# Where VectorE releases unused banks, and the first and last steps of a routed block, in a six-layer decoder kernel

## The chip, the cores and the metric

One core of a Trainium2 chip runs the kernel. Its engines work side by side, each on its own list of instructions, and wait for one another through semaphores: TensorE (PE in the rows: matrix products, with PEld for its weight loads), VectorE (DVE), ScalarE (ACT), GpSimd (POOL) and SyncE (SP), which issues the DMAs. The metric is device time in microseconds (us). Before the change the median of 3 runs is 2254.44 us (2253.81 to 2255.13).

## The reference, cut to what matters

The input x has 8 rows (batch entries) of 128 tokens by 512 features. Six layers follow one another, and each is added to x and normalised over the features:

```python
x = layernorm(x + attention0(x))                 # softmax attention, 32 heads
x = layernorm(x + linear_attention(x, ctx, ctx))
x = layernorm(x + lora_ffn(x))
x = layernorm(x + state_space(x))                # gated selective scan: most of the time
x = layernorm(x + attention1(x, ctx, ctx))       # cross attention with mixed heads
x = layernorm(x + routed_ffn(x))                 # 8 experts, two per token

# routed_ffn, per token
logits = x @ W_router.T
rw, sel = top_k(logits, 2); rw = softmax(rw)
h = x @ A.T                                      # 8 experts x rank 16 = 128 columns
out = x @ W_base.T + b_base + 2 * sum_e w_e * (h_e @ B_e.T)
```

`layernorm(x)` is (x - mean) / sqrt(variance + 1e-5), without gain or offset.

## The kernel before, in words

The residual `res` stays on chip as 128 tokens by 8 rows by 512 features. Each layer is a block of its own: all engines meet at its end before the next begins. Products in full precision are three products of halves: each operand is split into a high part (a rounded copy that ScalarE writes) and a low part (VectorE subtracts the high part), and `split_products` (L216 to L227) adds high x high, high x low and low x high. One product of 128 tokens by 512 by 512 is thus 12 matmuls.

**Norms.** The class `Norm` works in three steps: `gather` (statistics of a row, one VectorE instruction), `factors` (mean and 1/sqrt of the variance for a group of rows: an aggregation for each row, then 13 tiny steps in a chain, each waiting for the one before), and `apply` (one VectorE instruction for a row). `EARLY` is 6: factors are taken for rows 0 to 5 first and for rows 6 and 7 (`factors(dve, EARLY)`) apart.

**The attentions** (attention0 and attention1, which have the same frame) take two rows at a time. `run` loops over three pairs and writes the last one out. `attend` on VectorE goes through all score tiles (maximum, subtraction), inverts the sums of the softmax in four reciprocals (`invert(q)`), takes the next pair in (`enter_next`), takes norm factors in the last pair, projects the next pair (`project_next`), and adds the output products to `res`. On TensorE, after the last value products, `attend` computes the two output products "out" 0 and 1, one for each row. Product j reads the row's parts that GpSimd writes after reciprocals 2j and 2j + 1 (`divide_and_split`, L343 to L351 and L1791 to L1799), and counts them in `o_lo`.

Four PSUM banks go round in `ring_s`, in a fixed order of uses: the score tiles, then the transposed inputs of the next pair (x; in attention1 also the context c and the values v), then out 0 and out 1. A use may fill its bank once the fourth use before it has been counted as freed. In the last pair no next pair comes in, so TensorE counts these uses as filled and VectorE counts them as freed without touching them: the function `skip`, which waits for the last exponential and adds SKIPPED (2 in attention0, 6 in attention1) to the count. It is called in the place of the last pair's `project_next`, so behind `invert(3)` and the norm factors.

**The routed block** (`routed1`) is a pipeline over the 8 rows with a depth of 3. `run_slots` calls `slot(s, j)` for s = 0 to 10: slots 0 to 3 written out, 4 to 7 in a loop of two, 8 to 10 written out; `is_first` and a plain number s are thus known when the program is built. In slot s, row s is normalised into `xs` (VectorE), transposed (TensorE, tile x) and split into `xh` (ScalarE) and `xl` (VectorE); the bias is added to it in `res` (GpSimd); row s-1 gets its router and expert product (tile h), its two largest logits and their weights (VectorE, with an exponential on ScalarE), the weighted rows `hw`, and its large product (tile o: 12 matmuls); row s-2 has `hw` transposed (tile t), split into `hh` and `hl`, and multiplied into the same bank (3 matmuls); row s-3 is added to `res` and gathered. So TensorE's list is, in each slot: h, t, x, o (12), o (3).

Ahead of the slots ScalarE copies the high parts of the router rows (`ah`), the base weights (`wh`) and the expert rows (`bh`); VectorE writes the low parts `wl` and `bl` in slot 1 (`split_rest`), for which TensorE's first large product waits. VectorE takes the factors of rows 6 and 7, needed for slots 6 and 7, right after that. At the end, in slot 9, VectorE takes the factors of rows 0 to 5 and applies them, adds the last row in slot 10, and then does rows 6 and 7. SyncE stores rows in four pairs as the count `normed` grows.

Of the kernel before, what the change touches and what calls it, by code (L numbers as in the profile page):

```python
# [13 lines left out]
P = 128  # L14
B = 8
# [261 lines left out]
def attention0(nc, c, t, res, norm, x, w_attn, later):  # L277
# [5 lines left out]
    with ExitStack() as s:  # L283
# [42 lines left out]
        def run(eng, enter, project, attend, last_enter=lambda: None, last_project=lambda: None):  # L326

            with eng.Fori(0, PAIRS - 1) as it:
                attend(it, lambda: enter(it, it + 1), lambda: project(it, it + 1))
            attend(PAIRS - 1, last_enter, last_project)  # L330
# [22 lines left out]
        with nc.Block() as block:  # L353
# [90 lines left out]
            @block.vector  # L444
            def _(dve):
                dve.sem_inc(ring_s.freed, 4 + SPARE)
                dve.sem_inc(ring_o.freed, 2)
                dve.sem_inc(pv_done, GIVEN)
                dve.sem_inc(o_lo, 2)
                dve.sem_inc(probs_ready, 2)  # L450

                def split(i, name):
                    dve.wait_ge(w_hi, i + 1)
                    nc.vector.tensor_tensor(wl[name][:, :, :], raw[i][:, :, :], wh[name][:, :, :].bitcast(F32),
                                            ALU.subtract).then_inc(w_lo, 1)

                def low(dst, dst_hi, bank, j, ring):
                    cols = slice(j * P, (j + 1) * P)
                    nc.vector.tensor_tensor(dst[:, :, cols], bank[:, :].rearrange("p (k n) -> p k n", k=KT),
                                            dst_hi[:, :, cols].bitcast(F32), ALU.subtract).then_inc(ring.freed, 1)  # L460

                def enter(it, n):
                    for j in range(2):
                        bank = ring_s.to_read(dve, it, ("x", j))
                        dve.wait_ge(x_hi, nth(n, 2, j))
                        low(xl, xh, bank, j, ring_s)

                def project(it, n):

                    ring_a.wait_taken(dve, it, ("k", 1))  # L470
                    for j in range(4):
                        nc.vector.tensor_scalar(km[:, j], kT[:, :, :], t["head0"][:, j:j + 1], None, ALU.mult)\
                            .then_inc(km_ready, 1)

                def attend(it, enter_next, project_next):
                    link = Chain(dve, chain, LINKS, it)

                    def invert(q):
                        dve.wait_ge(copied, nth(it, 4, q))
                        carry(dve)  # L480
                        nc.vector.reciprocal(sums[:, q % 2, 2 * P:], ring_o.tiles[q % 2][:, 2 * P:]).then_inc(ring_o.freed, 1)

                    for i in range(NU):
                        if isinstance(it, int) and 2 <= i < 2 * PAIRS:

                            ring_s.wait_taken(dve, it - 1, ("out", 1))
                            norm.gather(dve, i - 2)
                        bank = ring_s.to_read(dve, it, i)
                        sc = bank[:, :].rearrange("p (h k) -> p h k", h=4)
                        link(nc.vector.tensor_reduce(peak[:, i % 2], sc, axis=AX.X, op=ALU.max))  # L490
                        dve.wait_ge(probs_ready, nth(it, NU, i - 2, 2))
                        nc.vector.tensor_tensor(shifted[:, i % 2].rearrange("p (h k) -> p h k", h=4), sc,
                                                peak[:, i % 2].unsqueeze(2).to_broadcast([P, 4, P]), ALU.subtract)\
                            .then_inc(ring_s.freed, 1)
                        if i % 4 == 2 and i >= 10:
                            invert(i // 4 - 2)
                    invert(2)
                    enter_next()
                    invert(3)
                    if isinstance(it, int):  # L500
                        norm.factors(dve, 0, EARLY)
                    project_next()
                    dve.wait_ge(res_in, 16)
                    for j in range(2):
                        bank = ring_s.to_read(dve, it, ("out", j))
                        row = norm.row(it * 2 + j)
                        nc.vector.tensor_tensor(row, bank[:, :], row, ALU.add).then_inc(ring_s.freed, 1)
                    if isinstance(it, int):
                        for j in range(2):
                            ring_s.wait_taken(dve, it, ("out", j))  # L510
                            norm.gather(dve, it * 2 + j)
                    assert link.n == LINKS

                enter(None, 0)
                for i, name in enumerate(ORDER):
                    split(i, name)
                project(None, 0)

                def skip():
                    dve.wait_ge(probs_ready, PAIRS * NU + 2)  # L520
                    dve.sem_inc(ring_s.freed, SKIPPED)

                run(dve, enter, project, attend, last_project=skip)

            @block.tensor
            def _(pe):
# [1187 lines left out]
def attention1(nc, c, t, res, norm, ctx, w_qkv, w_oT, b_o, small, later):  # L1714
# [5 lines left out]
    with ExitStack() as s:  # L1720
# [80 lines left out]
        with nc.Block() as block:  # L1801
# [118 lines left out]
            def _(dve):  # L1920
# [121 lines left out]
                    dve.wait_ge(probs_ready, PAIRS * NU + 2)  # L2042
                    dve.sem_inc(ring_s.freed, SKIPPED)

                run(dve, enter, project, attend, last_project=skip)

            @block.tensor
            def _(pe):
# [132 lines left out]
def routed1(nc, c, t, res, norm, out, raw):  # L2181
# [4 lines left out]
    with ExitStack() as s:  # L2186
# [22 lines left out]
        applied, biased, x_hi, hw_hi = (sem(n) for n in ("applied", "biased", "x_hi", "hw_hi"))  # L2209
        gap_ready, odds_ready, routed, hw_ready, chain = (sem(n) for n in ("gap", "odds", "routed", "hw", "chain"))  # L2210
        normed, stored = sem("normed"), sem("stored")

        ring_x = Banks(tiles("x", 2), sem("x_filled"), sem("x_freed"))
        ring_h = Banks(tiles("h", 1), sem("h_filled"), sem("h_freed"))
# [4 lines left out]
        with nc.Block() as block:  # L2219

            @block.sync
            def _(sp):
                for b in range(0, B, 2):
                    sp.wait_ge(normed, b + 2)
                    sp.dma_start(out[b:b + 2, :, :].rearrange("b t d -> t b d"), res[:, b:b + 2, :]).then_inc(stored, 16)
                sp.wait_ge(stored, 16 * (B // 2))

            @block.gpsimd
            def _(pool):
# [11 lines left out]
            @block.scalar  # L2241
            def _(act):
                raw.wait(act)
                nc.scalar.activation(ah[:, :, :], raw["a"][:, :, :], ACT.Copy).then_inc(w_hi, 1)
                nc.scalar.activation(wh[:, :, :], raw["w"][:, :, :], ACT.Copy).then_inc(w_hi, 1)  # L2245
                nc.scalar.activation(bh[:, :], raw["b"][:, :], ACT.Copy, scale=SCALING).then_inc(w_hi, 1)
                act.sem_inc(ring_h.freed, 1)

                def slot(s, j):
                    if live(s, 1):  # L2250
                        bank = ring_h.to_read(act, s - 1)
                        nc.scalar.activation(h[:, 1 - j], bank[:, 0:ER + E1], ACT.Copy).then_inc(ring_h.freed, 1)
                    if live(s, 2):
                        bank = ring_t.to_read(act, s - 2)
                        nc.scalar.activation(hh[:, j], bank[:, 0:P], ACT.Copy).then_inc(hw_hi, 1)
                    if live(s, 0):
                        bank = ring_x.to_read(act, s, j)
                        nc.scalar.activation(xh[j][:, :, :], bank[:, :].rearrange("p (k n) -> p k n", k=KT),
                                             ACT.Copy).then_inc(x_hi, 1)
                    if live(s, 1):  # L2260
                        act.wait_ge(gap_ready, s)
                        nc.scalar.activation(odds[:, :], gap[:, :], ACT.Exp).then_inc(odds_ready, 1)

                run_slots(act, slot, DEPTH)

            @block.vector
            def _(dve):
# [17 lines left out]

                def slot(s, j):
                    b, i = s - 1, 1 - j
                    link = Chain(dve, chain, LINKS, b)
                    if live(s, 2):
                        dve.wait_ge(biased, s - 1)  # L2290
# [1 line left out]
                        norm.apply(xs[:, j], s).then_inc(applied, 1)  # L2292
                    if is_first(b):
                        split_rest()
                        norm.factors(dve, EARLY)
                    if live(s, 3):
                        bank = ring_f.to_read(dve, s - 3, i)
# [8 lines left out]
                    if live(s, 1):  # L2306
# [2 lines left out]
                        carry(dve)  # L2309
                        link(nc.vector.max_index(top_at[:, :], top[:, :], logits))  # L2310
                        link(nc.vector.tensor_copy(chosen[:, :], top_at[:, 0:TOP]), wait=False)
                    if live(s, 3):
                        ring_f.wait_taken(dve, s - 3)
                        norm.gather(dve, s - 3)
                    if live(s, 0):
# [9 lines left out]
                    if live(s, 1):  # L2325
# [12 lines left out]
                                                h[:, i, 0:ER].rearrange("p (e r) -> p e r", e=E1),  # L2338
                                                route[:, :].unsqueeze(2).to_broadcast([P, E1, R1]), ALU.mult)\
                            .then_inc(hw_ready, 1)  # L2340
                    if isinstance(s, int) and s == B + 1:
                        norm.factors(dve, 0, EARLY)
                        for b in range(EARLY):
                            norm.apply(norm.row(b), b).then_inc(normed, 1)

                run_slots(dve, slot, DEPTH)
                norm.factors(dve, EARLY)
# [110 lines left out]
```

## Time and profile before

| what | value |
|---|---|
| median of 3 runs | 2254.44 us |
| the profiled execution | 2253.87 us |
| its span, first to last instruction | 2252.1 us |
| TensorE busy (PE) | 2104.8 us, 93% |
| weight loads (PEld) | 1647.7 us, 73% |
| VectorE busy | 1624.4 us, 72% |
| ScalarE busy | 1179.2 us, 52% |
| GpSimd busy | 932.1 us, 41% |
| TensorE's granted clock, mean | 0.973 |

The page also cuts the span into 40 slices of 56.3 us; for TensorE they read, as busy tenths and as granted clock in tenths:

```
PE   7998787999999999999999999999999879999977
PEclk9999988999999999999999999999999889999988
```

A 9 is 90% or more. Slices 4 to 6 and 32 and 33 are beginnings and ends of layers, and the last two are the end of attention1 and the routed block. The profiled execution is longer than its span by 1.8 us, the time around the first and last instruction. A granted clock of 1.0 is 2.4 GHz and 0.5 is 1.2 GHz, the two levels that the engine has. In a timeline row, the bracket says how long the engine stood before the instruction, and which engine's event released it; "DVEq L2043" is VectorE's sequencer, at an instruction that only changes a semaphore.

### The profile page before, as it was taken

To read this page: it belongs to the slowest core of one execution; us is meant where nothing else is said; L and a number is where in the kernel's file an instruction comes from. 1 tells how busy PE (TensorE), PEld (TensorE's weight loads), DVE (VectorE), ACT (ScalarE), POOL (GpSimd) and SP (SyncE) were. 2 spreads that over 40 slices of the span, in tenths; PEclk is the share of its full clock that TensorE was granted. 3 is DMA by queue.
4 is the path that set the end of the run, shared out by engine and by line. 5 is a ranking of instruction groups with operands and counts; after the bars stand their busy time and mean duration, and the time that the engine had idled before them with its cause. 6 is when DMAs were issued, how large, how long until landed. Compare 5 with 4: busy or idle time off the path is not lost. (4 is left out here: it accounts for less than half of the span.)

```text
span 2252.1 us, 43171 instructions
## 1 busy us (share of the span) xinstructions
PE 2104.8 (93%) x14464; PEld 1647.7 (73%) x14464; DVE 1624.4 (72%) x2392; ACT 1179.2 (52%) x1714; POOL 932.1 (41%) x675
## 2 busy tenths in 40 slices
PE   7998787999999999999999999999999879999977
PEld 5666665778878877878877877877887665775656
DVE  5666767886687687588588588588578558668678
ACT  4444413674575475376376277367356236566541
POOL 0111022583485386188188178168348200011021
PEclk9999988999999999999999999999999889999988
DMA  3000202111011011011011011011001020010000
GB/s 131 10 19 1 62 1 71 51 56 38 29 58 38 15 57 52 14 53 57 0 57 67 0 44 58 23 43 58 14 30 39 1 99 2 11 44 2 1 1 38
DMA packets 39445, 81.35 MB, mean 36 GB/s; under 512 B 8712, under 2 KB 10376, under 8 KB 39368
## 3 DMA queue, kind: packets, MB, share of 16 engines
q1 hardware_dynamic: 39288, 80.01, 10.6%
q8 instruction: 54, 0.88, 0.2%
q0 software_dynamic: 80, 0.26, 0.1%
q14 instruction: 23, 0.19, 0.0%
HBM read 77.37 MB, written 2.88 MB: 36 GB/s over the span
## 5 line engine op out<-in xcount | busy, mean ns | idle before, releaser
L1374 DVE SCALAR_TENSOR_TENSOR m_conv<-m_x,m_par,m_conv 128x508 f32<-128x508 f32 (+2 forms) x384 | 283.8, 739 | 25.6 <-ACT m_conv L1242 3.6
L1461 DVE TENSOR_TENSOR m_decay<-m_decay,m_cb 128x1024 f32<-128x1024 f32 x128 | 226.3, 1768 | 70.1 <-ACT m_decay L1318 70.1
L1213 POOL TENSOR_TENSOR m_yg<-m_yg,m_gate 128x512 f32 (+1 forms) x126 | 218.0, 1730 | 124.6 <-ACT m_gate L1330 109.8
L226 PE MATMUL m_x<-m_x_high,m_wih 128*128 128x512 f32 x512 | 221.0, 432 | 4.4 <-DVE m_conv L1374 4.4
L1498 DVE TENSOR_TENSOR m_ygl<-m_yg,m_ygh 128x512 fp32r<-128x512 f32 x128 | 88.6, 692 | 171.6 <-ACT m_ygh L1235 170.8
L1318 ACT ACTIVATE m_decay<-m_decay 128x1024 f32<-128x1024 f32 x128 | 136.0, 1062 | 143.0 <-DVE m_decay L1470 141.8
L1185 POOL TENSOR_TENSOR m_wil<-m_raw_in,m_wih 128x1024 fp32r<-128x1024 f32 x64 | 206.4, 3226 | 0.0
L1235 ACT ACTIVATE m_ygh<-m_yg 128x512 fp32r<-128x512 f32 x128 | 80.5, 629 | 240.3 <-PE m_y L226 233.7
L226 PE MATMUL m_y<-m_woh,m_ygh 128*128 128x512 f32 x512 | 203.0, 397 | 2.1 <-DVE m_ygl L1498 1.4
L226 PE MATMUL m_x<-m_x_high,m_wil 128*128 128x512 f32 x512 | 201.7, 394 | 0.0
L226 PE MATMUL m_y<-m_wol,m_ygh 128*128 128x512 f32 x512 | 200.5, 392 | 0.0
L226 PE MATMUL m_y<-m_woh,m_ygl 128*128 128x512 f32 x512 | 200.4, 391 | 0.0
L226 PE MATMUL m_x<-m_x_low,m_wih 128*128 128x512 f32 x512 | 200.2, 391 | 0.0
L226 PE MATMUL m_g<-m_x_high,m_wih 128*128 128x512 f32 x512 | 199.2, 389 | 0.0
L226 PE MATMUL m_g<-m_x_low,m_wih 128*128 128x512 f32 x512 | 199.2, 389 | 0.0
L226 PE MATMUL m_g<-m_x_high,m_wil 128*128 128x512 f32 x512 | 199.1, 389 | 0.0
L1221 POOL TENSOR_TENSOR m_squares<-m_squares,m_gate 128x512 f32<-128x512 f32 x128 | 166.0, 1297 | 12.0 <-DVE m_gate L1492 2.1
L1470 DVE TENSOR_SCALAR m_decay<-m_d 128x1024 f32<-128x1024 f32 x128 | 155.7, 1217 | 5.5 <-DVE m_cb L1386 5.5
L1185 POOL TENSOR_TENSOR m_ygl<-m_raw_bc,m_ygh 128x512 fp32r<-128x512 f32 x16 | 20.2, 1283 | 316.3 <-ACT m_ygh L1235 316.3
L1216 POOL TENSOR_TENSOR m_gate<-m_yg 128x512 f32 (+1 forms) x126 | 131.3, 1042 | 21.3 <-POOL m_yg L1213 13.2
L1791 POOL TENSOR_TENSOR c_mixer<-c_sums 128x256 f32<-128x256 f32 x16 | 11.8, 739 | 297.4 <-DVE c_sums L1979 297.4
L1662 PE MATMUL m_y<-m_decay,m_xdt 128*64 128x128 f32 x2048 | 127.6, 278 | 4.5 <-DVE m_decay L1461 4.5
(378 smaller groups left out, 5219.7 us busy)
## 6 DMA issues: line engine op xcount, KB each, us to landing
m_raw_in<-in_w_chunks SPq DMA_DIRECT2D x64, 512.0 KB, 3.3
m_raw_out<-in_w_out SPq DMA_DIRECT2D x64, 256.0 KB, 3.4
a_raw<-in_w_attn SPq DMA_DIRECT2D x4, 1024.0 KB, 9.8
m_raw_bc<-in_w_bc SPq DMA_DIRECT2D x8, 512.0 KB, 4.0
a_xin<-in_x SPq DMA_DIRECT2D x4, 512.0 KB, 3.9
res<-in_x SPq DMA_DIRECT2D x1, 2048.0 KB, 17.3
l_cin<-in_ctx SPq DMA_DIRECT2D x8, 256.0 KB, 2.7
m_diff_s<-cs_parts SPq DMA_DIRECT2D x128, 6.0 KB
```

The source lines that it names most:

```text
L226: ins = nc.tensor.matmul(out, a, b, start=first and k == 0 and m == 0, stop=last and k == n - 1 and m == 2)
L1185: nc.gpsimd.tensor_tensor(dst, src, high_part.bitcast(F32), ALU.subtract).then_inc(done, 1)
L1213: nc.gpsimd.tensor_tensor(y, y, gate[:, i, half], ALU.mult).then_inc(gated, 1)
L1216: nc.gpsimd.tensor_tensor(gate[:, i, half], y, y, ALU.mult).then_inc(squared, 1)
L1221: nc.gpsimd.tensor_tensor(sums, sums, gate[:, i, half], ALU.add).then_inc(summed, 1)
L1235: nc.scalar.activation(dst, src, ACT.Copy, scale=scale).then_inc(done, 1)
L1318: nc.scalar.activation(decay[:, half], decay[:, half], ACT.Exp).then_inc(decayed, 1)
L1374: ins = nc.vector.scalar_tensor_tensor(out=acc[:, :, d:], in0=bank[:, :, :P - d], scalar=taps(TAPS - 1 - d), in1=acc[:, :, d:], op0=ALU.mu ...
L1461: nc.vector.tensor_tensor(decay[:, half], decay[:, half], cb[:, 4 * half:4 * half + 4, :].rearrange("p b l -> p (b l)").unsqueeze(1) .to_b ...
L1470: nc.vector.tensor_scalar(decay[:, half].rearrange("p h n -> p (h n)"), bank[:, :], 0.0, None, ALU.min).then_inc(ring_d.freed, 1)
L1498: nc.vector.tensor_tensor(ygl[m][:, :, :], yg[:, 4 * m:4 * m + 4, b * P:(b + 1) * P], ygh[m][:, :, :].bitcast(F32), ALU.subtract).then_inc ...
L1662: ins = nc.tensor.matmul(bank[h * HD:(h + 1) * HD, cols], xdt[:, half, b, h * HD:(h + 1) * HD], decay[:, half, h, cols], start=True, stop= ...
```

## The change

In both attentions `skip` is called as `last_enter`, so after `invert(2)` and ahead of `invert(3)`. In the routed block:

- ScalarE copies row 0's high part before `wh` and `bh`, which move into slot 0 behind it.
- VectorE takes the factors of rows 6 and 7 in slot 3 (b = 2) and no longer in slot 1.
- In slot 9 VectorE gathers row 6 after the low part of row 7's weighted rows. After the factors of rows 0 to 5 it writes -mean x 1/sqrt(variance) for the six rows into a new tile `offset` (one instruction), and ScalarE then applies the six norms as scale x + offset.
- SyncE stores rows 0 to 5 in three pairs, counted in `x_hi`, and rows 6 and 7 one by one, counted in `normed`.

```diff
@@ attention0 and attention1, VectorE
-                run(dve, enter, project, attend, last_project=skip)
+                run(dve, enter, project, attend, last_enter=skip)
@@ routed1
+        offset = sb("offset", [P, EARLY])
@@ block.sync
-                for b in range(0, B, 2):
-                    sp.wait_ge(normed, b + 2)
-                    sp.dma_start(out[b:b + 2, :, :].rearrange("b t d -> t b d"), res[:, b:b + 2, :]).then_inc(stored, 16)
-                sp.wait_ge(stored, 16 * (B // 2))
+                for first in range(0, EARLY, 2):
+                    sp.wait_ge(x_hi, B + first + 2)
+                    sp.dma_start(out[first:first + 2, :, :].rearrange("b t d -> t b d"), res[:, first:first + 2, :])\
+                        .then_inc(stored, 16)
+                for b in range(EARLY, B):
+                    sp.wait_ge(normed, b - EARLY + 1)
+                    sp.dma_start(out[b, :, :], norm.row(b)).then_inc(stored, 16)
+                sp.wait_ge(stored, 16 * (EARLY // 2 + B - EARLY))
@@ block.scalar
-                nc.scalar.activation(wh[:, :, :], raw["w"][:, :, :], ACT.Copy).then_inc(w_hi, 1)
-                nc.scalar.activation(bh[:, :], raw["b"][:, :], ACT.Copy, scale=SCALING).then_inc(w_hi, 1)
...
                     if live(s, 0):
+                        high(s, j)
+                    if is_first(s):
+                        nc.scalar.activation(wh[:, :, :], raw["w"][:, :, :], ACT.Copy).then_inc(w_hi, 1)
+                        nc.scalar.activation(bh[:, :], raw["b"][:, :], ACT.Copy, scale=SCALING).then_inc(w_hi, 1)
...
                 run_slots(act, slot, DEPTH)
+                act.wait_ge(chain, LINKS * B + 1)
+                for b in range(EARLY):
+                    nc.scalar.activation(norm.row(b), norm.row(b), ACT.Identity, scale=norm.rstd[:, b:b + 1],
+                                         bias=offset[:, b:b + 1]).then_inc(x_hi, 1)
@@ block.vector
+                    last = isinstance(s, int) and s == B + 1
...
                     if is_first(b):
                         split_rest()
+                    if is_first(b - 2 if isinstance(b, int) else b):
                         norm.factors(dve, EARLY)
...
-                    if live(s, 3):
+                    if live(s, 3) and not last:
                         ring_f.wait_taken(dve, s - 3)
                         norm.gather(dve, s - 3)
...
-                    if isinstance(s, int) and s == B + 1:
+                    if last:
+                        ring_f.wait_taken(dve, s - 3)
+                        norm.gather(dve, s - 3)
                         norm.factors(dve, 0, EARLY)
-                        for b in range(EARLY):
-                            norm.apply(norm.row(b), b).then_inc(normed, 1)
+                        early = slice(0, EARLY)
+                        nc.vector.scalar_tensor_tensor(out=offset[:, :], in0=norm.mv[:, early, 0], scalar=-1.0,
+                                                       in1=norm.rstd[:, early], op0=ALU.mult, op1=ALU.mult)\
+                            .then_inc(chain, 1)
```

The function `high` holds the copy that stood in the slot before.

## Rows read from the trace of the kernel before

**Rows 1.** Windows view: length, busy (count) of five engines, TensorE clock, DMA share, GB/s.
```profile
2174.30:2179.60 5.30, 5.25 (x12) 4.13 (x13) 0.00 (x0) 0.00 (x0) 0.00 (x0) 0.50 0.02 5
...
2193.50:2196.80 3.30, 3.23 (x8) 2.55 (x9) 2.69 (x20) 0.11 (x2) 0.00 (x0) 0.50 0.00 0
```

**Rows 2.** Timeline of the second attention's end: start, us, engine, line, [idle before <- releaser].
```profile
2155.33 0.73 POOL L1799 TENSOR_TENSOR c_ol<-c_mixer,c_oh 128x256 fp32r<-128x256 f32 x1
...
2163.35 1.75 DVE L1979 RECIPROCAL c_sums<-c_bank 128x256 f32<-128x256 f32 x1
...
2167.39 0.40 PE L2112 MATMUL c_bank<-c_work,c_member 128*32 128x128 f32 x8
...
2171.78 0.72 POOL L1799 TENSOR_TENSOR c_ol<-c_mixer,c_oh 128x256 fp32r<-128x256 f32 x1
...
2174.35 0.77 PE L226 MATMUL c_bank<-c_wh_o,c_oh 128*128 128x512 f32 x1 [6.56 <-DVEq L2043]
...
2182.72 0.69 DVE L2007 TENSOR_TENSOR res<-c_bank,res 128x512 f32<-128x512 f32 x1 [2.18 <-PE c_bank L226]
```

**Rows 3.** Timeline, end of the first attention.
```profile
232.14 0.50 PE L226 MATMUL a_bank<-a_wh_o,a_oh 128*128 128x512 f32 x1
...
236.21 0.72 POOL L351 TENSOR_TENSOR a_ol<-a_attn,a_oh 128x256 fp32r<-128x256 f32 x1
...
236.99 0.50 PE L226 MATMUL a_bank<-a_wh_o,a_oh 128*128 128x512 f32 x1 [1.79 <-POOL a_ol L351]
...
238.75 0.63 PE L226 MATMUL a_bank<-a_wh_o,a_ol 128*128 128x512 f32 x1
...
241.64 0.69 DVE L507 TENSOR_TENSOR res<-a_bank,res 128x512 f32<-128x512 f32 x1 [2.14 <-PE a_bank L226]
```

**Rows 4.** Timeline, start of the routed block.
```profile
2187.27 0.61 ACT L2246 ACTIVATE r_bh<-r_b 128x512 fp32r<-128x512 f32 x1
...
2188.50 0.69 DVE L2318 TENSOR_TENSOR r_xl<-r_x,r_xh 128x512 fp32r<-128x512 f32 x1 [2.04 <-ACT r_xh L2258]
...
2189.56 2.28 DVE L2281 TENSOR_TENSOR r_wl<-r_w,r_wh 128x2048 fp32r<-128x2048 f32 x1
...
2189.79 3.18 POOL L2237 TENSOR_TENSOR res<-r_xs,r_bias 128x512 f32<-128x512 f32 x1 [2.21 <-DVE r_xs L214]
...
2191.76 1.76 DVE L2283 SCALAR_TENSOR_TENSOR r_bl<-r_b,r_bh 128x512 fp32r<-128x512 f32 x1
...
2193.57 0.80 PE L226 MATMUL r_o<-r_wh,r_xh 128*128 128x512 f32 x1 [0.62 <-DVE r_bl L2283]
...
2199.72 0.42 PEld L2370 LDWEIGHTS r_x<-ident,r_xs 128*128 128x128 f32 x4 [0.32 <-DVE r_xs L214]
```

**Rows 5.** Timeline, routed block, first and fourth slot.
```profile
2196.39 0.17 DVE L2305 MAX8 r_top<-r_h 128x8 f32<-128x8 f32 x1
...
2205.58 0.17 DVE L2305 MAX8 r_top<-r_h 128x8 f32<-128x8 f32 x1 [0.76 <-ACT r_h L2252]
...
2207.40 0.28 DVE L2323 TENSOR_TENSOR r_hl<-r_t,r_hh 128x128 fp32r<-128x128 f32 x1
...
2208.36 0.39 PE L226 MATMUL r_o<-r_bh,r_hh 128*128 128x512 f32 x1
```

**Rows 6.** Timeline, end of the routed block.
```profile
2240.82 2.82 DVE L214 TENSOR_SCALAR res<-res,norm_mv,norm_rstd 128x512 f32<-128x512 f32 x6
...
2247.95 1.00 DVE L214 TENSOR_SCALAR res<-res,norm_mv,norm_rstd 128x512 f32<-128x512 f32 x2
```

**Rows 7.** Windows view of the last stores.
```profile
2243.00:2243.50 0.50, 0.00 (x0) 0.00 (x0) 0.50 (x2) 0.00 (x0) 0.00 (x0) 0.50 1.01 381
...
2251.00:2251.50 0.50, 0.00 (x0) 0.00 (x0) 0.00 (x0) 0.00 (x0) 0.00 (x0) 0.50 0.48 176
```

**Rows 8.** ScalarE by line and form: shapes, count | busy us, mean ns | idle us.
```profile
L1242 ACT ACTIVATE m_conv<-m_x,m_par 128x512 f32<-128x512 f32 x128 | 98.6, 770 | 51.8 <-PE m_x L226 50.1 <-issue 1.6
...
L1318 ACT ACT_TABLE_LOAD x64 | 82.1, 1283 | 6.2 <-PE m_y L226 5.1
```

More of the change, by code:

```diff
@@ L2043, in skip @@
                     dve.sem_inc(ring_s.freed, SKIPPED)
-                run(dve, enter, project, attend, last_project=skip)
+                run(dve, enter, project, attend, last_enter=skip)
             @block.tensor
@@ L2244, in _, with high @@
                 nc.scalar.activation(ah[:, :, :], raw["a"][:, :, :], ACT.Copy).then_inc(w_hi, 1)
-                nc.scalar.activation(wh[:, :, :], raw["w"][:, :, :], ACT.Copy).then_inc(w_hi, 1)
-                nc.scalar.activation(bh[:, :], raw["b"][:, :], ACT.Copy, scale=SCALING).then_inc(w_hi, 1)
                 act.sem_inc(ring_h.freed, 1)
+                def high(s, j):
+                    bank = ring_x.to_read(act, s, j)
+                    nc.scalar.activation(xh[j][:, :, :], bank[:, :].rearrange("p (k n) -> p k n", k=KT),
+                                         ACT.Copy).then_inc(x_hi, 1)
                 def slot(s, j):
@@ L2256, in slot @@
                     if live(s, 0):
-                        bank = ring_x.to_read(act, s, j)
-                        nc.scalar.activation(xh[j][:, :, :], bank[:, :].rearrange("p (k n) -> p k n", k=KT),
-                                             ACT.Copy).then_inc(x_hi, 1)
+                        high(s, j)
+                    if is_first(s):
+                        nc.scalar.activation(wh[:, :, :], raw["w"][:, :, :], ACT.Copy).then_inc(w_hi, 1)
+                        nc.scalar.activation(bh[:, :], raw["b"][:, :], ACT.Copy, scale=SCALING).then_inc(w_hi, 1)
                     if live(s, 1):
```

## The prediction

> **What bounds the kernel now.** I read the page's engine shares first: TensorE is busy for 93% of 2252.1 us, so only time in which TensorE stands or runs slowly is open to change. The last slices of the page (busy tenths 7 at the end) and the chain of waits put such time at the ends of the attentions and in the routed block, which is where the diff works; so I read these three places in the timeline. The reader is to see three things. At the end of the second attention TensorE stands for 6.56 us, released by VectorE's sequencer (the SKIPPED count) and not by data: the two row parts that the first output product needs were written at 2156.06 (2155.33 + 0.73), and its last value product starts at 2167.39 [rows 2]. After that wait the first product's 12 matmuls run wholly at the granted clock 0.50, that is at 1.2 GHz, in 5.3 us [rows 1]. At the other end, after TensorE's last product, VectorE alone sets the end: six norms take 2.82 us, and the two norms of the last rows end at 2248.95 [rows 6], with one store behind them [rows 7].
>
> **The change part by part.** Times are those of the trace of before; its profiled run took 2253.87 us, 0.57 less than the median 2254.44, so I sum against 2253.87 and carry the difference to the median.
>
> *Skip ahead of the last reciprocal, first attention.* Its first output product starts at 232.14 without a wait [rows 3], seven us ahead of where the skip stands: its bank is freed by the scores. So nothing: 0 (moving two sequencer instructions can give or cost 0.1).
>
> *The same, second attention.* Here six uses (two x, two context, two value banks) are skipped, and the product waits for them. After the change VectorE gives them once the third reciprocal ends, 2163.35 + 1.75 = 2165.1 [rows 2]; the wait in front of it, for the last exponential, is over by then, as TensorE's last value product, which needs that exponential, starts at 2167.39. Product 0 then follows the last value product at 2167.7 (in the first attention it follows at the same distance) and ends before 2171. What is late next is product 1, which needs GpSimd's last row parts: 2171.78 + 0.72 = 2172.50 [rows 2]. This is the first attention's order, and so I take its length: from GpSimd's end, 236.21 + 0.72 = 236.93, to the last sum on VectorE at 241.64 is 4.71 us [rows 3]. The last sum thus starts at 2177.21 in place of 2182.72 [rows 2]: -5.5. VectorE's factor chain, which held the skip until 2174.3, is over before that and hides behind product 1. Bounds: 12 matmuls take 5.3 us at half clock [rows 1], so 2.65 at full: a last sum at 2175.2 to 2177.9, -7.5 to -4.8. The 4.71 lies between, since matmuls of 0.63 us stand in the middle of that product [rows 3]: the engine had stood 1.79 us before it, and its clock fell soon after it went on. The Trainium skill ("TensorE: Matmul & The Clock Gate", Part 1) says that idleness throttles the engine and activity releases it; read so, some 2 us of standing in place of 6.56 could leave the clock up, which the first attention's rows deny, and the sum would get the -7.5 end.
>
> *Routed block, x parts first.* ScalarE now does x's high part ahead of the w and b copies. The x low part (VectorE idled 2.04 us for it) and the second norm application come about 1.2 us earlier, but the w split still waits for both copies: they ended at 2187.88 (2187.27 + 0.61) and now have an x copy and its wait ahead of them, so some 1.5 us later; the w split starts at 2189.5 to 2189.9 against 2189.56 [rows 4]. What does change is beside it: GpSimd's bias sum (3.18 us, in the way of the b split) starts about 1.2 us earlier, while VectorE waits. Without it the b split should take what x's low part takes, 0.69 in place of 1.76: -1.07, of which about 0.3 goes to a w split that finds the bias sum still running. So the first large product starts at 2192.8 instead of 2193.57 [rows 4]: -0.75; bounds -1.1 and, if the copies come later than I think, +0.4.
>
> *Factors of rows 6 and 7 moved from the first to the fourth slot.* They run from the b split's end (2193.52) to 2196.39 [rows 4, 5], 2.9 us. In the first slot they lay beside the first large product and cost TensorE only the 0.32 us that it waited for the third x [rows 4]: -0.3. In the fourth slot VectorE has 0.76 us of idle ahead of its maximum, so the maximum and all behind it come 2.9 - 0.76 = 2.1 us later; the lead that VectorE gained in the first slot is gone by then, as each maximum waits for the router product of its slot. Queued behind is the low part of the weighted rows, now ready at 2207.40 + 0.28 + 2.1 = 2209.8, and TensorE wants it at 2208.36 [rows 5]: it stands 1.5 us. +1.5, bounds 0 (another lead that I don't see) and +2.6, if the chain's two-input steps meet GpSimd's bias sum as the b split did (+1.07). One slot later it is caught up: the slots are paced by TensorE.
>
> The start of the routed block is -0.75 - 0.3 + 1.5 = +0.45. Its bounds, -1.4 and +3.
>
> *Six norms to ScalarE, last two stored singly.* VectorE comes to 2240.82 as before (gathering row 6 behind the low part only swaps two steps). Then it has one 128x6 step, some 0.2, in place of 2.82 [rows 6]: row 7's sum, its factors and the last two norms come 2.6 us earlier and end at 2246.3. On ScalarE the six norms start at about 2241.1. Its instruction of the same kind (scale and bias per partition, 512 columns) takes 0.77 [rows 8], and 0.67 if neighbours overlap by a tenth: 4.0 to 4.6 us, done at 2245.1 to 2245.7, so ahead of VectorE. The stores are late next. A pair is 0.524 MB, 1.35 us at 381 to 390 GB/s [rows 7]. Before, the last pair's bytes ended at 2251.24 (0.48 of the last half microsecond), so they began at 2249.89, 0.94 after the norms' end. After, pair 1 is ready at 2242.5 and its bytes begin at 2243.45; 2.1 MB without a gap take 5.4 us: the last byte at 2248.9, -2.4. With norms of 0.77 the third pair is ready at 2245.7, bytes from 2246.65, then 1.35 and the two single rows 1.35: 2249.35, -1.9. I take -2.3; bounds -1.9 and -2.6 (VectorE's own lead, no queue at the stores).
>
> Sum: -5.5 + 0.45 - 2.3 = -7.35 on 2253.87: 2246.5, or 2247.1 on the median. I write 2246.9, between them.
>
> **The rivals.** A measurement tells this kernel from no change at 0.2%, 4.5 us, which is 2249.9.
>
> (a) The clock stays up through product 1: -7.5 - 2.3 + 0.45, about 2245.0. For it: the wait is 2 us, not 6.56. Against it: the first attention, whose order is the same and whose matmuls go to 0.63 us [rows 3]. 0.15.
>
> (b) The stand in the fourth slot lets the clock fall as 1.79 us did in the first attention: what that cost there, 4.71 against 2.65, is +2, and 2249.0. Against it: routed slots have TensorE busy nearly throughout. 0.12.
>
> (c) Slower: that fall lasts. TensorE has 27 us of work from 2208.36 to the end of its products; every microsecond of it at half clock costs one more, and from 7.4 us on the change loses. All of it would give 2274. For it: after the second attention's wait half clock held for 5.3 us, and in the routed block's start it still held at 2196.8 [rows 1]. Against it: both times it rose again while the engine worked, and the stand is short. 0.03.
>
> (d) ScalarE's Identity asks for a table: 1.283 us a load [rows 8] ahead of the first norm, so the stores end 1.3 later, 2248.2. Against it: the second attention mixes Identity and Exp, and the only rows of table loads are elsewhere. 0.04.
>
> (e) The change doesn't do what it says: the skipped banks are not what TensorE waits for last, and -5.5 falls away: 2252.4, the same. Against it: all data of product 0 are there from 2167.4 on [rows 2]. 0.05.
>
> **How the numbers follow.** The forecast has 0.61. Its own range, by the bounds of its terms with the larger ones not all at once, is 2245.0 to 2249.0. With (a), (b) and (d) taken in, 2243.8 to 2250.4 leaves less than 2 in 10 outside. Faster by over 0.2%: nearly all of the forecast, (a), two thirds of (b), most of (d): 0.85. Within 0.2%: (e), the rest of (b) and an edge of the forecast: 0.11. Slower: (c) and what I don't see: 0.04.
>
> **What would show it.** Step 1: TensorE's first product at the second attention's end follows the value products without the 6.56 us, stands about 1.9 us ahead of product 1, and the last sum is 5.5 us earlier against the reciprocal. Step 2: the b split takes about 0.7. Step 3: in the fourth slot the factors stand ahead of the row sum, and TensorE waits some 1.5 us for the low part. Step 4: six ScalarE norms of 0.63 to 0.77 us, and store bytes without a gap up to the end. The prediction is wrong if product 1 starts much later than GpSimd's row parts, if the clock is low beyond the first slots, or if the end lies by more than a microsecond elsewhere than 2.3 earlier against the factor chain.

## The result and the profile after

The changed kernel takes 2250.84 us (median of 20 runs, 2245.94 to 2251.96). The kernel before, timed beside it, takes 2254.26 us (20 runs, 2249.28 to 2255.41). The ratio is 0.9984, with an interval from 0.9978 to 0.9990: 3.4 us faster, real, but under half of what was forecast and 0.4 us above the range.

The two profiled executions can't simply be subtracted. They took 2253.87 and 2245.94 us, 7.9 us apart, and the one of after is the fastest of its 20. Of the difference, 4.80 us is there when the last reciprocal of the second attention starts (2168.42 in before, 2163.62 in after). The change doesn't move that start: it scatters from run to run, 2168.27 us in the profile of e2 (below), which is the same as after up to there, and 2163.44 in that of e7, which is the same as before. So I compare stage by stage, each from its own start. The stages are cut at instructions of the timeline:

- A, from that reciprocal to the attention's last sum (L2007);
- B, from there to the first large product of the routed block (the first matmul into r_o);
- C, from there to the router product of row 2 (matmuls into r_h);
- D, from there to the router product of row 3, one slot later, in which the moved factors stand;
- E, from there to the gathering of the six rows' factors;
- F, from there to the end of the span.

| kernel | A | B | C | D | E | F | sum | to before | medians, to before |
|---|---|---|---|---|---|---|---|---|---|
| before | 14.30 | 10.85 | 10.13 | 5.35 | 28.61 | 14.44 | 83.68 | | |
| after | 8.79 | 10.42 | 10.87 | 10.01 | 28.25 | 12.24 | 80.58 | -3.10 | -3.42 |
| e1_factors_slot2 | 8.79 | 10.41 | 10.81 | 5.36 | 28.40 | 12.27 | 76.04 | -7.64 | -8.70 |
| e2_factors_behind_sum | 8.80 | 10.42 | 10.87 | 7.16 | 28.91 | 12.27 | 78.43 | -5.25 | -5.46 |
| e3_skip_only | 8.79 | 10.86 | 10.73 | 5.36 | 28.62 | 14.48 | 78.84 | -4.84 | -6.29 |
| e4_filler_slot4 | 8.78 | 10.43 | 10.97 | 8.44 | 28.27 | 12.21 | 79.10 | -4.58 | -4.85 |
| e5_tail_only | 14.19 | 10.86 | 10.12 | 5.36 | 28.39 | 12.23 | 81.15 | -2.53 | -2.40 |
| e6_slot2_old_copies | 8.78 | 10.85 | 10.60 | 5.36 | 28.39 | 12.23 | 76.21 | -7.47 | -6.60 |
| e7_factors_slot4_only | 14.19 | 10.86 | 9.69 | 11.04 | 28.44 | 14.44 | 88.66 | +4.98 | +6.03 |
| e9_slot2_fillers | 7.24 | 9.96 | 9.45 | 5.35 | 28.72 | 12.25 | 72.97 | -10.71 | -10.60 |

The sums agree with the medians to 1.5 us or better, though each comes from one execution. The change gains 5.5 us in A and 2.2 us in F, and gives back 4.7 us in D.

Stage A in the timeline of after, which answers to [rows 2] (start, us, engine, line, and in brackets the idle time before and its releaser):

```profile
2162.92 0.50 PE L226 MATMUL c_bank<-c_wh_o,c_oh 128*128 128x512 f32 x1
...
2163.62 1.76 DVE L1979 RECIPROCAL c_sums<-c_bank 128x256 f32<-128x256 f32 x1 [3.32 <-ACT c_sums L1876]
...
2166.98 0.72 POOL L1799 TENSOR_TENSOR c_ol<-c_mixer,c_oh 128x256 fp32r<-128x256 f32 x1
...
2167.76 0.50 PE L226 MATMUL c_bank<-c_wh_o,c_oh 128*128 128x512 f32 x1 [1.78 <-POOL c_ol L1799]
...
2168.48 0.63 PE L226 MATMUL c_bank<-c_wh_o,c_ol 128*128 128x512 f32 x1
...
2172.41 0.69 DVE L2007 TENSOR_TENSOR res<-c_bank,res 128x512 f32<-128x512 f32 x1 [2.35 <-PE c_bank L226]
```

The first product (2162.92) has no wait left. The second waits 1.78 us for GpSimd's row parts, then runs partly at 0.63 us a matmul, half clock. From GpSimd's end (2166.98 + 0.72 = 2167.70) to the last sum it is 4.71 us, the length borrowed from the first attention.

The start of the routed block in the same view, which answers to [rows 4]:

```profile
2178.75 1.28 POOL L2242 TENSOR_TENSOR res<-r_xs,r_bias 128x512 f32<-128x512 f32 x1 [1.48 <-DVE r_xs L214]
...
2179.02 0.62 ACT L2268 ACTIVATE r_bh<-r_b 128x512 fp32r<-128x512 f32 x1
...
2179.67 2.50 DVE L2294 TENSOR_TENSOR r_wl<-r_w,r_wh 128x2048 fp32r<-128x2048 f32 x1 [1.07 <-ACT r_bh L2268]
...
2182.10 0.68 DVE L2296 SCALAR_TENSOR_TENSOR r_bl<-r_b,r_bh 128x512 fp32r<-128x512 f32 x1
...
2182.83 0.80 PE L226 MATMUL r_o<-r_wh,r_xh 128*128 128x512 f32 x1 [0.92 <-DVE r_bl L2296]
...
2187.69 0.63 PE L226 MATMUL r_o<-r_wh,r_xl 128*128 128x512 f32 x1
```

The b split takes 0.68 us, its bias sum now lying ahead of it. Counted from the last sum, the w split starts 0.42 us later than before (7.26 against 6.84) and takes 0.22 us more. All twelve matmuls of the first large product run at half clock.

The slot with the moved factors, which answers to [rows 5]:

```profile
2190.24 0.17 DVE L2320 MAX8 r_top<-r_h 128x8 f32<-128x8 f32 x1 [4.28 <-ACT r_h L2260]
...
2193.89 0.24 DVE L207 BATCH_NORM_AGGREGATE norm_mv<-norm_stats 128x2 f32<-128x6 f32 x2
...
2194.12 1.28 POOL L2242 TENSOR_TENSOR res<-r_xs,r_bias 128x512 f32<-128x512 f32 x1 [6.73 <-DVE r_xs L214]
2194.16 1.25 DVE L208 TENSOR_SCALAR norm_var<-norm_mv 128x2 f32<-128x2 f32 x1
...
2195.12 0.60 PE L2389 MATMUL r_x<-ident,r_xs 128*128 128x128 f32 x4
...
2197.63 0.16 DVE L172 SCALAR_TENSOR_TENSOR norm_rstd<-norm_n,norm_rstd 128x2 f32<-128x2 f32 x1
2197.83 0.69 DVE L2313 TENSOR_TENSOR res<-r_o,res 128x512 f32<-128x512 f32 x1
2198.43 0.16 DVE L2320 MAX8 r_top<-r_h 128x8 f32<-128x8 f32 x1
2198.57 0.57 PE L226 MATMUL r_o<-r_wh,r_xh 128*128 128x512 f32 x1 [2.85 <-DVE res L2313]
...
2198.94 0.63 PE L226 MATMUL r_o<-r_wl,r_xh 128*128 128x512 f32 x1
...
2200.25 0.28 DVE L2338 TENSOR_TENSOR r_hl<-r_t,r_hh 128x128 fp32r<-128x128 f32 x1
...
2202.32 0.39 PE L226 MATMUL r_o<-r_wh,r_xh 128*128 128x512 f32 x1
```

TensorE stands 2.85 us ahead of the third large product. It waits for "res L2313", row 0's sum, which reads the PSUM bank that this product is to overwrite: ring_f has two banks and this is their third use. The sum stands behind the whole factor chain. The low part r_hl, for which I had priced a wait, is ready at 2200.53 and wanted only at 2203.01. One slot earlier, at 2190.24, VectorE had stood for 4.28 us. The chain of waits of after runs through exactly these steps (start, us, engine, group):

```profile
2193.51 0.46 DVE r_xs L214
2194.16 1.27 DVE norm_var L208
...
2197.83 0.70 DVE res L2313
2198.57 5.30 PE r_o L226 x15
...
2205.73 3.50 PE r_o L226 x15
```

The 15 matmuls behind the stand take 5.30 us, those of the next slot 3.50. The windows view (length, busy time of five engines, granted clock, DMA share, GB/s) shows the clock of the two stretches, and then the stores at the end, which answer to [rows 7]:

```profile
2183.50:2188.50 5.00, 5.00 (x15) 3.94 (x13) 2.29 (x9) 0.00 (x0) 1.28 (x1) 0.50 0.00 0
...
2198.50:2202.30 3.80, 3.73 (x9) 2.94 (x10) 3.39 (x17) 0.20 (x1) 0.00 (x0) 0.55 0.00 0
2202.30:2206.00 3.70, 3.70 (x26) 3.37 (x25) 1.52 (x6) 0.69 (x3) 1.29 (x1) 1.00 0.02 4
...
2238.00:2238.50 0.50, 0.00 (x0) 0.00 (x0) 0.42 (x3) 0.50 (x2) 0.00 (x0) 0.50 1.00 385
...
2242.50:2243.00 0.50, 0.00 (x0) 0.00 (x0) 0.00 (x0) 0.00 (x0) 0.00 (x0) 0.50 0.99 389
2243.00:2243.50 0.50, 0.00 (x0) 0.00 (x0) 0.00 (x0) 0.00 (x0) 0.00 (x0) 0.50 0.65 250
```

The store bytes run from 2238 to 2243.3 without a gap: every half microsecond up to 2243.0 has a share of 0.95 or more. The end of the timeline, which answers to [rows 6]:

```profile
2235.11 0.17 DVE L2361 SCALAR_TENSOR_TENSOR r_offset<-norm_mv,norm_rstd 128x6 f32<-128x6 f32 x1
...
2235.32 4.33 ACT L2276 ACTIVATE res<-res,r_offset,norm_rstd 128x512 f32<-128x512 f32 x6 [4.38 <-DVE r_offset L2361]
...
2239.57 1.00 DVE L214 TENSOR_SCALAR res<-res,norm_mv,norm_rstd 128x512 f32<-128x512 f32 x2
```

Six norms in 4.33 us, 0.72 each, without a table load ahead of them. VectorE's two norms end at 2240.57, and the queue of stores sets the end.

### The profile page after: what moved, and what is told of

Its sections match the earlier page's. It is cut to its first block and busy times, and to the rows that moved or that the text cites. A ratio compares the mean times of both kernels' runs of the same rounds, so it can differ in the third digit from the quotient of the medians.

```text
span 2244.2 us, 43174 instructions
## 1 busy us (share of the span) xinstructions
PE 2103.2 (94%) x14464; PEld 1647.5 (73%) x14464; DVE 1620.1 (72%) x2387; ACT 1183.7 (53%) x1720; POOL 929.3 (41%) x675
## 3 DMA queue, kind: packets, MB, share of 16 engines
q1 hardware_dynamic: 39304, 80.01, 10.6%
```

## The experiments

Each was timed beside the kernel before. e1 to e4 shared 24 runs of it (median 2253.71 us), e5, e6, e7 and e9 29 (2253.17 us).

**The factors one slot earlier** (the third slot, where VectorE stands for 4.28 us in after):

```diff
-                    if is_first(b - 2 if isinstance(b, int) else b):
+                    if is_first(b - 1 if isinstance(b, int) else b):
                         norm.factors(dve, EARLY)
```

> The changed kernel with one edit: the factors of rows 6 and 7 stand in the third slot (s = 2) and no longer in the fourth. Bank theory: in the fourth slot the third row's large product waits 2.85 us for its bank, which row 0's sum frees, and that sum is queued behind the factors; the stand then lets the clock fall. In the third slot VectorE idles 4.28 us ahead of its maximum, so the 2.9 us of factors hide there: no wait of 2.85 us, no product at half clock after it, from the second router product to the fourth 5.4 us each, and the median 4.5 us below the changed kernel's 2250.84: 2246 to 2247. Low-part theory (the prediction's): 1.5 us of it goes: 2249.3. Rival, that the routed block's loss is the clock's chance alone: 2250.8, within 1 us of the changed kernel.

Measured: 2245.01 us (6 runs), ratio 0.9966 (0.9954 to 0.9978). D is 5.36, that of before, and E is unharmed. The third large product, in the fourth slot, starts without a wait and at full clock (start, us in e1's timeline):

```profile
2195.75 0.48 PE L226 MATMUL r_o<-r_wh,r_xh 128*128 128x512 f32 x1
...
2196.54 0.39 PE L226 MATMUL r_o<-r_wh,r_xh 128*128 128x512 f32 x1
```

So the place of the factors alone costs the changed kernel its 4.7 us in D, and all else in it is worth 8.7.

**The factors in the same slot, but behind row 0's sum**:

```diff
-                    if is_first(b - 2 if isinstance(b, int) else b):
-                        norm.factors(dve, EARLY)
                     if live(s, 3):
...
                             .then_inc(ring_f.freed, 1)
+                    if is_first(b - 2 if isinstance(b, int) else b):
+                        norm.factors(dve, EARLY)
```

> The changed kernel with the factors still in the fourth slot, but behind row 0's sum in place of ahead of it. Bank theory: the bank is free in time, the 12 matmuls of the third row start without a wait, and what is left is the low part of the weighted rows, late by 1.3 to 1.5 us behind those 12 matmuls: median 2247.5 to 2249, and the profile shows one TensorE wait of 1 to 1.6 us released by the low part in place of 2.85 released by the sum. Low-part theory: nothing changes, the low part is as late as before, 2250.8. Rival (chance of the clock): 2250.8.

Measured: 2248.25 us (11 runs), ratio 0.9979 (0.9970 to 0.9988). The bank is free in time, and what waits is the low part. From e2's timeline:

```profile
2200.13 0.48 PE L226 MATMUL r_o<-r_wh,r_xh 128*128 128x512 f32 x1
...
2204.72 0.50 PE L226 MATMUL r_o<-r_bh,r_hh 128*128 128x512 f32 x1 [1.54 <-DVE r_hl L2338]
```

This is the wait of the prediction, "1.5 us for the low part", and D is 1.81 longer than before. The two slots behind it take 5.60 and 5.46 us in place of 5.36, so E is 0.51 longer than in e1: VectorE isn't caught up one slot later. The wait exists where the sum is ahead of the factors. In the changed kernel the bank wait stands in front of it and swallows it.

**Unread matmuls ahead of the waiting product** (the factors stay as in after, TensorE doesn't stand):

```diff
+                    if is_first(b - 2 if isinstance(b, int) else b):
+                        for k in range(12):
+                            nc.tensor.matmul(spare[:, :], wh[:, k % KT, 0:P], wl[:, k % KT], start=True, stop=True)
                     if live(s, 1):
```

> The changed kernel with 12 added matmuls (weights high x low, 512 columns, into an unused bank, read by nobody) on TensorE in the fourth slot, ahead of the large product that waits. They last 2.8 us at full clock, as long as the wait. If the stand is what lets the clock fall, the engine goes on at full clock and the 12 matmuls behind it take 2.8 instead of 4.4 us: 1 to 1.7 us below the changed kernel's median, 2249.2 to 2249.8. If the clock falls for another reason, they are at half clock still, and the median is at 2250.8 or up to 0.5 above.

Measured: 2248.86 us (11 runs), ratio 0.9979 (0.9970 to 0.9988). The same late bank, with the clock kept up (e4's timeline):

```profile
2200.06 2.99 PE L2396 MATMUL r_spare<-r_wl,r_wh 128*128 128x512 f32 x12
2203.13 0.50 PE L226 MATMUL r_o<-r_wh,r_xh 128*128 128x512 f32 x1
2203.46 0.40 PE L226 MATMUL r_o<-r_wl,r_xh 128*128 128x512 f32 x1
```

D is 8.44 in place of 10.01. So of the 4.66 that D lost, 1.57 is the clock that falls in the stand, and 3.1 the late bank itself. The split rests on one profile of each kernel; the medians (4.85 and 3.42 us below before) point the same way, but their intervals overlap.

**The factor move alone, on the kernel before**:

```diff
                     if is_first(b):
                         split_rest()
+                    if is_first(b - 2 if isinstance(b, int) else b):
                         norm.factors(dve, EARLY)
```

> The kernel before with the factors of rows 6 and 7 moved from the second slot to the fourth, and nothing else. Bank theory: TensorE's third large product waits 2.5 to 3 us for the bank that row 0's sum frees, most runs lose 1 to 1.7 us of clock behind it, and the second slot gives 0.3 to 1 back: 2 to 4.5 us slower, 2256 to 2258. The prediction's step: 1.2 us slower, 2255. Rival, that the loss needs the rest of the change: within 1 us of the kernel before.

Measured: 2259.20 us (12 runs), ratio 1.0026 (1.0016 to 1.0035): 6.0 us slower, a microsecond more than expected, and the one part tested here that makes the kernel slower. From its timeline:

```profile
2203.04 0.79 PE L226 MATMUL r_o<-r_wh,r_xh 128*128 128x512 f32 x1 [2.83 <-DVE res L2299]
2203.63 0.63 PE L226 MATMUL r_o<-r_wl,r_xh 128*128 128x512 f32 x1
...
2207.90 0.63 PE L226 MATMUL r_o<-r_wh,r_xl 128*128 128x512 f32 x1
```

It is the same bank wait, without the other parts, and here all twelve matmuls are at half clock. In C it gains 0.44, the third x's wait being gone.

**The skip alone, on the kernel before** (the same line in both attentions):

```diff
-                run(dve, enter, project, attend, last_project=skip)
+                run(dve, enter, project, attend, last_enter=skip)
```

> The kernel before with the skip moved ahead of the last reciprocal in both attentions, and nothing else. If the second attention's gain is what the two profiles show, 5.5 us at its last sum, and nothing behind it gives it back: 2248.7, 5.5 below the kernel before. If the shorter stand leaves the clock up in some runs, up to 2 us more. Rival, that an earlier end of the attention is lost again at the start of the routed block (a colder TensorE there): only 3 to 4 us, 2250.5.

Measured: 2247.42 us (7 runs), ratio 0.9976 (0.9964 to 0.9987). A falls by 5.51, as in every kernel with the skip, but C grows by 0.60: TensorE's clock rises later into the first large product. Without the skip (before, e5, e7) the router product behind that product comes 4.34 to 4.42 us after the product's start; in the kernels with it (after, e1 to e4, e6) 5.25 to 5.29. Of these 0.9 us, 0.3 comes back one slot later, since the third x then waits for nothing, and 0.6 of the skip's gain is lost, a part that I hadn't listed. Why the clock rises later, no run shows.

**The tail alone, on the kernel before** (six norms on ScalarE, last rows stored singly; its core):

```diff
                 run_slots(act, slot, DEPTH)
+                act.wait_ge(chain, LINKS * B + 1)
+                for b in range(EARLY):
+                    nc.scalar.activation(norm.row(b), norm.row(b), ACT.Identity, scale=norm.rstd[:, b:b + 1],
+                                         bias=offset[:, b:b + 1]).then_inc(x_hi, 1)
...
-                        for b in range(EARLY):
-                            norm.apply(norm.row(b), b).then_inc(normed, 1)
+                        early = slice(0, EARLY)
+                        nc.vector.scalar_tensor_tensor(out=offset[:, :], in0=norm.mv[:, early, 0], scalar=-1.0,
+                                                       in1=norm.rstd[:, early], op0=ALU.mult, op1=ALU.mult)\
+                            .then_inc(chain, 1)
```

> The kernel before with the end of the routed block alone changed: row 6 gathered behind the low part, the offset step, six norms on ScalarE, rows 6 and 7 stored singly. From the first aggregation of the last factors to the span's end the profile of before has 14.44 us and those of the changed kernels 12.2 to 12.3: 2.2 us below the kernel before, 2251.5, if that part stands by itself. A rival, that the longer run of stores only hides behind the rest: less than 1 us, 2253.

Measured: 2250.77 us (11 runs), ratio 0.9993 (0.9983 to 1.0003). The times alone don't quite tell it from no change; stage F does, 12.23 against 14.44.

**w and b copies ahead of the x part again, on e1**:

```diff
                 nc.scalar.activation(ah[:, :, :], raw["a"][:, :, :], ACT.Copy).then_inc(w_hi, 1)
+                nc.scalar.activation(wh[:, :, :], raw["w"][:, :, :], ACT.Copy).then_inc(w_hi, 1)
+                nc.scalar.activation(bh[:, :], raw["b"][:, :], ACT.Copy, scale=SCALING).then_inc(w_hi, 1)
```

> The kernel with the factors in the third slot (2245.0), with ScalarE's copies of the w and b parts ahead of row 0's x part again, as in the kernel before. If x first is worth what the profiles show between the attention's last sum and the first large product (10.41 against 10.85 us), this is 0.4 us slower, 2245.4; with the x part and the second bias sum late as before, the b split should take 1.76 again instead of 0.68. If x first matters for the clock too (an earlier start of the router product), 1 us or more. Rival, that x first costs by itself: faster, 2244.5.

Measured: 2246.57 us (12 runs), ratio 0.9968 (0.9958 to 0.9979). B is 0.44 longer than in e1 and C 0.21 shorter. So x first gains 0.44 to the first large product and half of it is gone one product later. The sums of the stages differ by 0.2 us and the medians, each against its own kernel before, by 2.1; the two ratios' intervals overlap. So what x first is worth in the end stays open between these.

**Unread matmuls at the ends of blocks, on e1**: 8 between the second attention's two output products and 6 behind them, then 1, 2 and 2 full-precision ones (r_spare) in the routed block's start.

```diff
+                        if isinstance(it, int) and j:
+                            for _ in range(8):
+                                nc.tensor.matmul(banks[4][:, :], wh["o"][:, 0, 0:P], wl["o"][:, 0], start=True, stop=True)
                         pe.wait_ge(o_lo, nth(it, 4, 2 * j + 1, 2))
...
                     if is_first(b):
+                        fill(2)
                         pe.wait_ge(w_lo, 3)
```

> The kernel with the factors in the third slot, and matmuls that nobody reads on TensorE where it stands: 8 between the second attention's two output products, 6 behind the second, and 1, 2 and 2 products of 512 columns in full precision ahead of the routed block's first transposes, router product and large product. If it is standing that brings half clock there, the second output product takes 2.8 in place of 4.6 us, the router product 1.3 in place of 2.6, and the first large product 2.8 in place of 5.1: 2 to 4 us below 2245.0, 2241 to 2243. If the engine's clock is low there for another reason, the added work only costs: 2245 to 2247.

Measured: 2242.57 us (5 runs), ratio 0.9955 (0.9937 to 0.9973), the fastest of all, 10.6 us below the kernel before. Its interval overlaps that of e1; it is the stages that tell the two apart (72.97 against 76.04). From its timeline:

```profile
2173.52 1.99 PE L2138 MATMUL c_bank<-c_wl_o,c_wh_o 128*128 128x512 f32 x8
2175.49 0.50 PE L226 MATMUL c_bank<-c_wh_o,c_oh 128*128 128x512 f32 x1
2175.82 0.39 PE L226 MATMUL c_bank<-c_wl_o,c_oh 128*128 128x512 f32 x1
...
2188.53 0.50 PE L226 MATMUL r_o<-r_wh,r_xh 128*128 128x512 f32 x1 [0.88 <-DVE r_bl L2303]
2188.87 0.39 PE L226 MATMUL r_o<-r_wl,r_xh 128*128 128x512 f32 x1
```

With TensorE kept at work, the attention's second product and the whole first large product run at full clock: A is 1.55 shorter than in e1, C 1.36, B 0.45. The half clock there came from standing, not from those products.

## Why the prediction missed

**The first attention, 0:** right. From its last reciprocal to the end of GpSimd's last row parts it is 4.07 to 4.09 us in all ten profiles, with the skip in either place.

**The second attention, -5.5:** right in mechanism and size (-5.51). The wait for VectorE's sequencer is gone, the second product is late next, and the first attention's 4.71 us holds to the hundredth. Rival (a), a clock that stays up, didn't come about: in all six kernels with the skip and without fillers at this place A is 8.78 to 8.80. But that the clock falls behind such a stand was read from one row, and in the first attention it fell in only six of ten profiles (last section), so the agreement to the hundredth is in part luck. The price of (a) was too high: from GpSimd's end to the last sum, with the clock up, it is 3.11 us (first attention of after) and not 2.65, which makes -7.1, and e9, where fillers hold the clock, has -7.06.

**x parts first, -0.75:** right in mechanism, the b split takes 0.68 us. The size was -0.43, since the w split started 0.42 us later and met the rest of the bias sum.

**The third x's wait, -0.3:** e7, where it stands alone, shows -0.44 in C. In the changed kernel there was nothing to gain: the first large product is slower after the skip, and the third x waits for nothing even where the factors stay in the second slot (e3). What is left is that slower product, C +0.74 (e3: +0.60), and it is missing from the sum.

**The factors in the fourth slot, +1.5, bounds 0 and +2.6: here the prediction failed.** It measured +4.66. I wrote "queued behind is the low part of the weighted rows" and priced only that. Step 3 does say that the factors stand ahead of the row sum, but no term of the forecast prices that. VectorE's queue behind the factors begins with row 0's sum, and that sum frees the bank of the next large product. TensorE wants the bank 12 matmuls before it wants the low part. With the sum ahead of the factors the step costs about what I said (e2: +1.81 in D, and 0.5 in E); with the sum behind them 3.1; and the stand of 2.85 us lets the clock fall, another 1.57 (e4). That last term is rival (b), which I held as an alternative to the forecast, where it comes on top of it. I priced it at 2 from 4.71 against 2.65; with the 3.11 above it is 1.6, which is what e4 shows.

About a third of the 3.1 is a longer chain: it took 3.94 us (2193.89 to 2197.83) and not 2.9. One step, norm_var, took 1.25 us in place of 0.17: GpSimd's bias sum had begun at 2194.12, 0.04 us earlier, and ended at 2195.40, with norm_var's end (2195.41). I had put such an encounter in the upper bound, for two-input steps. norm_var has one input. This share is arithmetic, 1.25 less 0.17: no run has the slot without the bias sum.

**Six norms to ScalarE, -2.3:** measured -2.20 in F (e5: -2.21). The norms took 0.72 us each, the stores are late next and run without a gap. Rival (d) fell: no table was loaded.

**Rivals (c) and (e):** half clock lasted 3.8 us in the slot and then rose, so (c) fell; the skip does what it says, so (e) fell. Taken together, the forecast of 2246.9 with the measured errors (D +3.2, C +1.0, B +0.3, E -0.4, F +0.1) gives 2251.1, beside the measured 2250.84.

## What to carry to other kernels

When work is moved on an in-order engine, list what is queued behind it, each instruction, and for each ask what its completion frees. A read that returns a PSUM bank is as much a producer as one that writes data, and can be wanted first, here 12 matmuls earlier. Put such a block where its engine stands anyway (here one slot earlier, 4.28 us of idle time), and price a stand of TensorE twice, as the wait and as the slower work that can follow it.

## What was not expected of the hardware

**The clock's fall after the same stand is not the same in every run.** At the first attention's end TensorE stands 1.78 to 1.84 us in all ten profiles of this study. In six (before, e1, e2, e4, e6, e9) the granted clock fell behind it, in four (after, e3, e5, e7) it did not. The place of the skip doesn't decide it: both outcomes occur with the old one (before against e5 and e7) and with the new one (e1 against after). The windows view of after over the product behind it, the clock third from the right:

```profile
236.00:242.00 6.00, 3.02 (x12) 2.17 (x12) 4.60 (x15) 0.00 (x0) 0.43 (x1) 1.00 0.00 0
```

The same stretch in the windows view of before:

```profile
236.00:242.00 6.00, 4.62 (x12) 3.31 (x12) 3.26 (x13) 0.00 (x0) 0.79 (x2) 0.72 0.00 0
```

Between GpSimd's row parts and the last sum it is 3.11 us in the one and 4.71 in the other. I had read [rows 3] as what such a stand always does; it is one of two outcomes, here 1.6 us apart. Some of the 6 us over which runs of one kernel spread may come from such places. The Trainium skill ("TensorE: Matmul & The Clock Gate", Part 1) says that idleness throttles TensorE and activity releases it. The stands of 2.85 us and e4's and e9's fillers agree with the direction of that; the four profiles with 1.8 us of standing and a clock of 1.00 show that a short stand needn't have the effect.

**A small one-input step of VectorE can be held for the length of a GpSimd instruction.** norm_var, 128 by 2 numbers, took 1.25 us (ended 2195.41) beside a GpSimd sum that ended at 2195.40. In e2 it started 0.69 us into such a sum (2198.75 to 2200.03) and took 0.62, to 2200.06. Where no GpSimd sum ran it took 0.17 (before, e3, e5). In e1, e4, e6, e7 and e9 it took 1.25 or 1.26 and ended within 0.03 us of such a sum too. It isn't chance: in all these kernels the factors stand right behind the norm that starts the bias sum. Not every small step is held: in e2 the aggregation (2199.16, 0.24 us) ran inside the same sum at its usual length. The Trainium skill ("SBUF — State Buffer", Who interferes with whom) names tensor_scalar, which norm_var is, among the steps that can take ports shared with GpSimd, and says that whoever starts first holds them for its whole instruction; ends that agree to 0.03 us fit that.
